# A layer norm moved into the node-weight stage, another norm moved behind the next row's early work, and the heads' factors made between the input norm's steps

### What is the reference?

```python
h = max(layernorm(x), 0)                       # block 0: node-specific weights
A_stack = [I, A, 2 A@A - I]
w = einsum('nd,dkio->nkio', embedding, weight);  b = einsum('nd,do->no', embedding, bias)
x = x + einsum('bnki,nkio->bno', einsum('knm,bmc->bnkc', A_stack, h), w) + b
h = max(layernorm(x), 0)                       # block 1: A+I scaled by degree on both sides, then W
x = x + einsum('bnd,kd->bnk', einsum('bmd,nm->bnd', h, A_hat), W)
h = max(layernorm(x), 0)                       # block 2: 8 masked attention heads and an output attention
x = x + attention_heads(h, adj, Wh, bh, W_out, b_out)
h = max(layernorm(x), 0)                       # block 3: two graph products, each with a weight and a relu
x = x + relu(A @ relu(A @ h @ W0) @ W1)
```

### What was edited?

- In `prepare`, TensorE waits for the four small loads that its factors need, not for all; ScalarE makes the factors of the heads after steps 3 and 4 of the input norm (of steps 0 to 5) instead of after it. The rows of adj are waited for where graph product "0" stages them, and that product is unrolled.
- In `node_weights`, rows 1 to 7 are staged for the transposes by transfers from tile to tile instead of four ScalarE copies, into one tile instead of two; the weights' high parts are made on VectorE; the bias is added by GpSimd in each pair, not by one VectorE instruction over all of `res` ahead; the loops are unrolled.
- `layernorm("1")` is gone: its steps are done by tile in `node_weights`, those of row t-1 during row t (its scaling by degree and splits during rows t+1 and later), and the last row's behind the loop.
- In `MixNorm` the norm's VectorE steps of a row come after the early work and the split of the row that follows.

```diff
+                    for k in range(2):
+                        sp.dma_start(w1_rows[:, k, :], l1_w).then_inc(early_in, 16)
+                    sp.dma_start(wh_rows[:], wh.rearrange("h c d -> c h d")).then_inc(early_in, 16)
+                    sp.dma_start(bh_rows[:], bh).then_inc(early_in, 16)
+
+                    def load_adj(k):
+                        for t in ADJ_TILES[k]:
+                            sp.dma_start(adjs[:, t, :], adj[t * P:(t + 1) * P, :]).then_inc(adj_in[k], 16)
+
+                    load_adj(0)
                     sp.dma_start(emb_s[:], emb.rearrange("(t p) d -> p t d", p=P)).then_inc(loaded, 16)
-                    for k in range(2):
-                        sp.dma_start(w1_rows[:, k, :], l1_w).then_inc(loaded, 16)
-                    sp.dma_start(wh_rows[:], wh.rearrange("h c d -> c h d")).then_inc(loaded, 16)
-                    sp.dma_start(bh_rows[:], bh).then_inc(loaded, 16)
                     for k in range(2):
                         sp.dma_start(w_heads[k * C:(k + 1) * C, :, 0:HID], wh.rearrange("h c d -> c h d")).then_inc(loaded, 16)
                     sp.dma_start(w_heads[:, :, HID + 2:], w_out.rearrange("(h d) o -> d h o", d=P)).then_inc(loaded, 16)
@@ -241,18 +254,14 @@
                         for k in range(2):
                             sp.dma_start(bd3[k * C:(k + 1) * C, layer, k * C:(k + 1) * C],
                                         l3_w.rearrange("(l f g) -> l f g", l=2, f=C)[layer]).then_inc(loaded, 16)
-                    for t in range(T):
-                        sp.dma_start(adjs[:, t, :], adj[t * P:(t + 1) * P, :]).then_inc(adj_in, 16)
-                    sp.wait_ge(adj_in, 16 * T)
-                    sp.wait_ge(loaded, 16 * SMALL)
-                    for sem in x_in:
-                        sp.wait_ge(sem, 16 * PER_CHUNK)
+                    for k in (1, 2):
+                        load_adj(k)
...
+                    def factors(k):
+                        if k == 3:
+                            a.wait_ge(pe_done, 1)
...
+                            ins.then_inc(act_done, 1)
+                        elif k == 4:
+                            a.wait_ge(pe_done, 4)
...
+                    ln.scalar(a, factors)
...
-                    pe.wait_ge(loaded, 16 * SMALL)
+                    pe.wait_ge(early_in, 16 * EARLY)
...
-                    def stage(t, u):
+                    def stage(t, u, again=False):
+                        if degrees and not again:
+                            k = min(t // 2, 2)
+                            a.wait_ge(adj_in[k], 16 * len(ADJ_TILES[k]))
...
+        class TileNorm:
...
+            def centre(self, v, t):
+                total, mean = self.stat[:, t, 0], self.stat[:, t, 1]
+                nc.vector.tensor_reduce(total, res[:, t], AX.X, ALU.add).then_inc(self.total_ok, 1)
+                v.wait_ge(self.total_ok, self.past + t + 1)
+                nc.vector.tensor_scalar(mean, total, 1.0 / C, None, ALU.mult).then_inc(self.mean_ok, 1)
+                v.wait_ge(self.mean_ok, self.past + t + 1)
+                nc.vector.tensor_tensor(act[:, t], res[:, t], mean.unsqueeze(2).to_broadcast([P, B, C]),
+                                        ALU.subtract).then_inc(self.centred, 1)
+
+            def variance(self, v, t):
+                v.wait_ge(self.squared, self.past + t + 1)
+                nc.vector.tensor_reduce(self.stat[:, t, 2], self.square[:, t % self.slots], AX.X, ALU.add)\
+                    .then_inc(self.var_ok, 1)
+
+            def scale(self, v, t):
+                rstd = self.stat[:, t, 4]
+                v.wait_ge(self.rooted, self.past + t + 1)
+                nc.vector.reciprocal(rstd, self.stat[:, t, 3]).then_inc(self.rstd_ok, 1)
+                v.wait_ge(self.rstd_ok, self.past + t + 1)
+                nc.vector.scalar_tensor_tensor(out=act[:, t], in0=act[:, t], scalar=0.0,
+                                               in1=rstd.unsqueeze(2).to_broadcast([P, B, C]), op0=ALU.max,
+                                               op1=ALU.mult).then_inc(self.act_ok, 1)
+
+            def squares(self, a, t):
+                a.wait_ge(self.centred, self.past + t + 1)
+                if t >= self.slots:
+                    a.wait_ge(self.var_ok, self.past + t + 1 - self.slots)
+                nc.scalar.activation(self.square[:, t % self.slots], act[:, t], ACT.Square).then_inc(self.squared, 1)
+
+            def root(self, a, t):
+                a.wait_ge(self.var_ok, self.past + t + 1)
+                nc.scalar.activation(self.stat[:, t, 3], self.stat[:, t, 2], ACT.Sqrt, scale=1.0 / C,
+                                     bias=tiny[:, 0:1]).then_inc(self.rooted, 1)
+
         class MixNorm(Mix):
 
...
             def vector_late(self, v, t, u):
+                if t >= 1:
+                    v.wait_ge(self.mix_used, t + 1)
+                    self.norm.centre(v, t - 1)
+                if t >= 2:
+                    self.norm.variance(v, t - 2)
+                if t >= 3:
+                    self.norm.scale(v, t - 3)
                 Mix.vector_late(self, v, t, u)
-                self.centre(v, t)
-                if t >= 1:
-                    self.variance(v, t - 1)
-                if t >= 2:
-                    self.scale(v, t - 2)
 
             def vector_last(self, v):
-                self.scale(v, T - 2)
-                self.variance(v, T - 1)
-                self.scale(v, T - 1)
-                v.wait_ge(self.act_ok, T)
-
+                v.wait_ge(self.mix_used, T + 1)
+                self.norm.centre(v, T - 1)
+                self.norm.variance(v, T - 2)
+                self.norm.scale(v, T - 3)
+                self.norm.variance(v, T - 1)
+                self.norm.scale(v, T - 2)
+                self.norm.scale(v, T - 1)
+                v.wait_ge(self.norm.act_ok, self.norm.past + T)
 
...
+                    sp.dma_start(bias_rows[:], l0_b).then_inc(bias_in, 16)
+                    for t in range(1, T):
+                        sp.wait_ge(turned_ok, 4 * t)
+                        sp.dma_start(node_a[:, :, 0, :], act[:, t]).then_inc(moved, 16)
+                        sp.dma_start(node_a[:, :, 1, :], y1[:, t]).then_inc(moved, 16)
+                        sp.wait_ge(turned_ok, 4 * t + 2)
+                        for k in range(2):
+                            sp.dma_start(node_a[:, :, k, :], y2[:, t]).then_inc(moved_b, 16)
...
+                    def scale_rows(t):
+                        a.wait_ge(norm.act_ok, norm.past + t + 1)
+                        nc.scalar.activation(y1[:, t], act[:, t], ACT.Copy, scale=dinv[:, t:t + 1]).then_inc(y_ok, 1)
+                        a.wait_ge(y_ok, t + 1)
+                        nc.scalar.activation(high[:, t], y1[:, t], ACT.Copy).then_inc(y_high, 1)
+
+                    nc.scalar.activation(node_a[:, :, 0, :], act[:, 0], ACT.Copy)
+                    nc.scalar.activation(node_a[:, :, 1, :], y1[:, 0], ACT.Copy).then_inc(staged, 1)
+                    a.wait_ge(turned_ok, 2)
+                    for k in range(2):
+                        ins = nc.scalar.activation(node_a[:, :, k, :], y2[:, 0], ACT.Copy)
+                    ins.then_inc(staged, 1)
+                    stage_emb(0)
                     for which in range(2):
+                        split_high(0, which)
+                    nc.scalar.activation(std[:], deg[:], ACT.Sqrt, bias=ones[:, 0:1]).then_inc(std_ok, 1)
+                    a.wait_ge(bias_ps, 1)
+                    nc.scalar.activation(bias, prod[1][:, 0].rearrange("p (t o) -> p t o", t=T), ACT.Copy)\
+                        .then_inc(bias_ok, 1)
+                    a.wait_ge(dinv_ok, 1)
+                    for t in range(T):
+                        for unit in range(UNITS):
+                            scale_late(t, unit)
+                            if unit == 0 and t < T - 1:
+                                wait_apart(a, prod_used, UNITS * t + 2)
+                                wait_apart(a, scaled_ok, UNITS * t + 2)
+                                stage_emb(t + 1)
+                            if unit == 1 and t >= 2:
+                                scale_rows(t - 2)
+                            if unit in (2, 4) and t < T - 1:
+                                split_high(t + 1, unit // 2 - 1)
+                            if unit == 3 and t >= 1:
+                                norm.squares(a, t - 1)
+                            if unit == 6 and t >= 1:
+                                norm.root(a, t - 1)
+                    norm.squares(a, T - 1)
+                    scale_rows(T - 2)
+                    norm.root(a, T - 1)
+                    scale_rows(T - 1)
...
+                                    pe.wait_ge(moved, 32 * (t + 1))
+                                    pe.wait_ge(high_ok, 4 * t + 2)
+                                    turn(turned_a)
                                 if unit == 3:
-                                    turn(node_b, turned_b)
```

(193 more changed lines are left out.)

250 lines of the change are left out of this document (66 added, 184 removed).

### What does the profiler show before the change?

How to read it: one execution, slowest core, us unless ns; L and a number is a source line. 1 busy time by engine, 2 the same in 40 slices (tenths; PEclk the granted TensorE clock), 3 DMA queues, 4 the chain that set the end, 5 groups by cost and what they waited for, 6 DMA issues and landing times. The chain is left out here.

```text
span 2658.9 us, 47264 instructions
## 1 busy us (share of the span) xinstructions
PE 2441.4 (92%) x14481; PEld 1484.1 (56%) x14481; DVE 2196.5 (83%) x3307; ACT 1886.6 (71%) x3509; POOL 601.3 (23%) x637
## 2 busy tenths in 40 slices
PE   4989947799999999999999999999999997999499
PEld 4779945455555455555545555545555553555277
DVE  5245565899999999999989999999999995999622
ACT  4346652688787788888778878877787875888443
POOL 1026620311121212121121211111121212344300
PEclk9989978899999999999999999999999998999799
DMA  4000000001111110101001011100010101000001
GB/s 114 0 17 0 0 4 28 17 16 21 21 20 21 22 21 18 24 17 24 17 22 20 17 25 17 24 18 21 20 21 21 20 21 44 1 0 0 0 0 32
DMA packets 64899, 51.17 MB, mean 19 GB/s; under 512 B 44488, under 2 KB 46032, under 8 KB 64592
## 3 DMA queue, kind: packets, MB, share of 16 engines
q1 hardware_dynamic: 64720, 48.99, 8.4%
HBM read 44.51 MB, written 4.46 MB: 18 GB/s over the span
## 5 line engine op out<-in xcount | busy, mean ns | idle before, releaser
L1108 ACT ACTIVATE scoreh<-scoreh,lowh 128x1024 f32<-128x1024 f32 x513 | 590.9, 1152 | 235.8 <-DVE lowh L1095 213.5
L1085 DVE TENSOR_TENSOR scoreh<-s_psh,adjs 128x1024 f32<-128x1024 f32 x514 | 624.6, 1215 | 50.4 <-PE s_psh L1055 36.7
L1095 DVE CUSTOM_DVE_ANT_0 scoreh<-scoreh,zeroh 128x1024 f32<-128x1024 f32 x513 | 654.6, 1276 | 0.0
L1065 PE MATMUL turnedh<-ident,scoreh 128*128 128x128 f32 x4096 | 564.9, 281 | 19.5 <-ACT prob_th L1118 13.8
L1118 ACT ACTIVATE prob_th<-turnedh 128x512 f32<-128x512 f32 x1024 | 550.8, 591 | 21.4 <-PE turnedh L1065 19.5
L1065 PEld LDWEIGHTS turnedh<-ident,scoreh 128*128 128x128 f32 x4096 | 439.7, 141 | 214.2 <-issue 136.5
L1075 PE MATMUL o_psh<-prob_th,valuesh 128*64 128x512 f32 x2064 | 499.5, 605 | 0.0
L1354 POOL TENSOR_TENSOR cat<-cat,positive 128x512 f32<-128x512 f32 x130 | 166.4, 1280 | 1010.4 <-ACT positive L1307 1010.4
L1090 DVE TENSOR_SCALAR zeroh<-scoreh 128x1024 f32<-128x1024 f32 x514 | 366.5, 713 | 0.1
L1055 PE MATMUL s_psh<-v_hh,xx_hh 64*128 64x512 f32 x1030 | 260.0, 501 | 11.9 <-issue 8.8
L1055 PEld LDWEIGHTS s_psh<-v_hh,xx_hh 64*128 64x128 f32 x1030 | 96.7, 184 | 303.6 <-issue 192.2
(11 more groups left out here) (229 smaller groups left out, 3905.9 us busy)
## 6 DMA issues: line engine op xcount, KB each, us to landing
rinv_rows<-rinv_line SPq DMA_DIRECT2D x129, 256.0 KB, 4.0
adjs<-in_adj SPq DMA_DIRECT2D x8, 512.0 KB, 7.2
rinv_line<-rinvh SPq DMA_DIRECT2D x129, 2.0 KB, 1.4
res<-in_x SPq DMA_DIRECT2D x8, 256.0 KB, 5.0
res_kept<-res SPq DMA_DIRECT2D x8, 256.0 KB, 2.0
res_again<-res_kept SPq DMA_DIRECT2D x1, 2048.0 KB, 7.9
out<-res_again SPq DMA_DIRECT2D x8, 256.0 KB, 2.6
w_heads<-in_L_gnn_Wh SPq DMA_DIRECT2D x2, 256.0 KB
```

The costliest lines, as they stand in the source:

```text
L1065: ins = nc.tensor.transpose(self.turned[k][:, m * P:(m + 1) * P], self.score[:, j % 4, c:c + P], ident[:])
L1085: nc.vector.tensor_tensor(self.score[:, j % 4, :], self.s_ps[j % 2][:], adjs[:, j, :], ALU.mult)\
L1095: nc.vector.tensor_tensor_reduce(self.score[:, j % 4, :], self.score[:, j % 4, :], self.zero[:, j % 2, :], 1.0, 3.0e38, ALU.add, ALU.min, ...
L1108: nc.scalar.activation(self.score[:, j % 4, :], self.score[:, j % 4, :], ACT.Exp, scale=-1.0, bias=self.low[:, slot, j:j + 1], accum_out=s ...
```

### How long did it take before?

| | |
|---|---|
| Time, median of 3 runs | 2659.04 us (2658.44 to 2659.37) |
| The profiled execution | 2660.74 us, its span 2658.9 us |
| Busy: TensorE matmul | 2441.4 us, 92% |
| Busy: VectorE, ScalarE, GpSimd | 2196.5, 1886.6, 601.3 us |
| TensorE busy, 100 to 200 us | 20.00, 20.00, 16.53, 11.18, 20.00 us of each 20 |
| TensorE busy, 320 to 480 us | 19.76, 0.00, 3.98, 20.00, 18.07, 17.23, 10.16, 6.82 us of each 20 |

### What did the forecast say?

The prediction took TensorE to set the time, with four stretches in which it waits. Gains of 21 + 9.5 + 4 + 1 less 4 for the loop gave 31.5 us, hence 2627.5 us, range 2616 to 2641.

### Did it help?

The kernel now needs 1.5% less time.

The changed kernel takes 2620.43 us, the median of 4 runs (2615.69 to 2622.43), against 2659.20 us for the kernel before (4 runs, 2658.44 to 2660.34): 38.8 us less, a ratio of 0.9851 with a 95% interval of 0.9834 to 0.9868. The profiled execution took 2622.04 us, its span is 2620.2 us.

A forecast was written before the change was run, and what follows sets the result against it.

The forecast's parts named there:

- The gap: Between node weights and third graph product: TensorE's 36 us wait for the second norm becomes 15 us, gain 21 us.
- The third product: Third graph product: seven rows lose their 1.38 us wait for the node tile behind VectorE's norm steps, gain 9.5 us.
- The node weights' first product: Start of the node weights, at 170.79 us before: 4 us sooner through weights split on VectorE and less staging.
- the earlier start of the first graph product: First product's start, at 40.66 us before: 1 us gained, as the factors' matmuls stand before the last chunk's split.
- The loop: Node weights' loop: 0.5 us a row charged, 4 us, for added GpSimd and VectorE work and slightly late staging transfers.
- GpSimd's idle time would be nearly used up: Node weights' loop: bias add, low split and VectorE's excluding norm instructions use nearly all of GpSimd's 38.9 us idle.
- The strongest way to be slower: Node weights: transfers and GpSimd both fall behind, each of eight rows grows by 5 us, time 2668 us.

### Why was the prediction right, and where its sizes were off?

The forecast was 31.5 us faster, 2627.5 us with a range of 2616 to 2641; the kernel became 38.8 us faster, 2620.4 us. The main cause of the measured outcome is that TensorE no longer stands still for two norms: the gap between the node weights and the third product fell from 36.3 to 15.9 us, and the third product from 82.0 to 68.2 us. Each was shown by undoing it alone: with the second norm in a block of its own the gap was 36.4 us again and the kernel took 2637.5 us; with the third norm's steps behind their own row again the product took 81.7 us and the kernel 2634.2 us.

- *The gap, forecast 21 us, measured 20.3.* The forecast added up the chain of one tile: sums on GpSimd, mean, square, variance, root, scale, two copies, low part, start of the next block. These steps came in this order. The forecast calls their sum 15 us, but the terms that it lists give 14.1; it left out the 1.4 us from TensorE's last matmul to the first of the sums, and with them the terms give 15.5, where 15.9 was measured. So the closeness of the 15 is in part luck. Two steps were held by GpSimd on the way, the mean with 0.61 us instead of 0.17 and the scaling with 1.43 instead of 0.69.
- *The third product, forecast 9.5 us, measured 13.9: the term that was mis-sized.* The forecast took the wait of one middle row, 1.38 us, times seven. The kernel before had six waits for the node tile, of 0.54, 1.38, 1.39, 1.38, 2.22 and 4.99 us, 11.9 in all, and one of 1.90 us is left: 10.0 us. In the last two rows TensorE has no more transposes of adj to do, so the same chain on VectorE shows as a longer wait. In or just behind the last two of these waits the granted clock fell from 2.4 to 1.2 GHz, at 443.5 and 453.7 us. In a run with the old order and idle transposes of TensorE in these two waits it stayed at 2.4 GHz until after the last node transposes, and the product became 2.1 us shorter, 79.6 instead of 81.7 us. The Trainium skill, page "TensorE: Matmul & The Clock Gate", Part 1, says that TensorE runs at 1.2 GHz after it has idled and at 2.4 GHz when kept busy; that run agrees, with node transposes of 0.66 us instead of 1.12. Of the other 1.8 us, 0.6 stand in the last eight weight matmuls, 1.52 instead of 2.08 us; the rest is spread over the rows: a middle row became 1.6 us shorter though its wait was 1.4 us. No run takes these apart.
- *The node weights' first product, forecast 4 us sooner beside 1 us for the earlier start of the first graph product, measured 3.4 in all.* The 4 us were taken from the start at 170.79 us, which moves with that of the first graph product, so the forecast's sum counts that gain twice. The first graph product began 1.3 us sooner; with the factors of the heads made after the input norm again this was lost. The rest is 2.3 us, because VectorE stood idle until the weights had landed at 158.2 us and then had 9 us of splits before it. That is read from the trace, not tested.
- *The loop, forecast 4 us longer, measured 2.4.* The forecast named two causes, GpSimd and VectorE in each other's way and transfers a little late, and both are in the trace. The centring took 1.44 us on average beside GpSimd and 0.69 without it, and the 8-wide mean 0.72 instead of 0.17, while the reductions kept their 0.68. But TensorE has two units in store, and of all that only 0.6 us reached it; 1.8 us were two late transfers, which stayed (1.6 us) when the norm was taken out. The stretch at half clock at the start was longer, 5.4 instead of 3.0 us, and against it the last row has 16 transposes fewer; nothing isolates these two. That GpSimd's idle time would be nearly used up was wrong: 25.6 us are left of 38.9.
- *Not forecast: 3.1 us in the attention.* Its instructions are the same. What differs is short stretches at the lower clock. Each lies in or just behind a wait of TensorE of about 3 us, which stands at the same three places of the work in every execution; the clock fell there at 924.8, 1358.2 and 1795.2 us before, and at 886.2 and 1323.1 us after, but not at the third place. One such place before, with the clock down, and the third after, with the clock up:
```profile
1358.75 0.79 PE L1055 MATMUL s_psh<-v_hh,xx_hh 64*128 64x512 f32 x2 [3.06 <-issue]
```
```profile
1758.31 0.49 PE L1129 MATMUL s_psh<-v_hh,xx_hh 64*128 64x512 f32 x2 [3.16 <-issue]
```

Stretches of 50 us around the three places, before and then after:
```profile
900.00:950.00 50.00, 46.08 (x268) 24.60 (x264) 43.51 (x63) 36.06 (x65) 7.55 (x7) 0.97 0.10 20
1340.00:1390.00 50.00, 46.37 (x258) 24.16 (x257) 43.24 (x64) 34.98 (x63) 7.41 (x8) 0.93 0.08 18
1780.00:1830.00 50.00, 46.93 (x261) 25.14 (x261) 43.16 (x62) 36.64 (x65) 9.32 (x9) 0.93 0.08 19
```
```profile
865.00:915.00 50.00, 46.89 (x264) 25.44 (x264) 43.36 (x62) 35.92 (x66) 7.55 (x7) 0.93 0.05 18
1305.00:1355.00 50.00, 47.15 (x268) 24.98 (x267) 45.42 (x65) 36.97 (x68) 8.34 (x8) 0.97 0.07 18
1745.00:1795.00 50.00, 46.84 (x276) 24.73 (x274) 46.17 (x66) 39.57 (x71) 10.31 (x10) 1.00 0.08 18
```
The granted clock, the number behind the counts, is 0.97, 0.93, 0.93 before and 0.93, 0.97, 1.00 after; matching ScalarE's exponents one by one, the kernel after gains 1.8 us at the second place and 2.4 us at the third, and loses 1.2 us at the end of the heads. In the profiled execution with the third norm's steps put back all three were 1.00, and it gained 2.6, 3.0 and 2.8 us there. So these microseconds come and go with the execution; no run shows that the change causes them, and as far as the 38.8 us hold them they are luck. They may also explain much of the 7 us between the fastest and the slowest run of one kernel: of the four with the third norm's steps put back, the fastest, 2627.9 us, had a mean clock of 0.973 and the others, 2633.1 to 2635.7 us, had 0.968 to 0.969.

The 7.3 us by which the gain exceeded the forecast are 4.4 in the third product, 3.1 in the attention, 1.6 in the loop and 0.5 behind the third product, less 2.3 in the gap, the starts of the first product and of the node weights, and the first two products.

The strongest way to be slower, five microseconds more in each row of the node weights, did not come: the eight rows together grew by 2.4 us.

### What carries over to other kernels?

A norm that stands as a block between two stages of matmuls can be cut by tile into the stage before it, as long as the other engines have idle time there and TensorE has results in store; what remains is one tile's chain, and it can be summed from the rows. When a chain on another engine holds TensorE in each row, add up all its waits over the stage, the last rows first: there TensorE has less of its own work, waits longest, and may pay again in the clock. Differences below a few microseconds are read from the traces stage by stage, since the clock's short dips alone move the total by that much.

### What did the runs show of the hardware?

- VectorE and GpSimd hold each other up, by the kind of instruction. Beside GpSimd's adds, in the kernel after from 170 to 345 us (min/median/max in ns):
```profile
L671 DVE TENSOR_REDUCE stat<-res x8: 676/686/687, 196.8 to 344.6; 128x8 f32<-128x512 f32 x8
L673 DVE TENSOR_SCALAR stat<-stat x7: 645/654/895, 197.5 to 325.4; 128x8 f32<-128x8 f32 x7
L675 DVE TENSOR_TENSOR act<-res,stat x7: 691/1739/1744, 198.5 to 326.1; 128x512 f32<-128x512 f32 x7
```
The reduction is not touched; the 8-wide multiplication takes 170 ns when alone and 654 here; the centring, with two tiles as inputs, takes up to 1.05 us longer. It goes the other way too: beside the centring of 691 ns that began at 198.46 us, a GpSimd add took 1.27 us instead of 0.74. The Trainium skill, page "SBUF — State Buffer", section "Who interferes with whom", states that the two engines share a port pair which one instruction holds to its end, that an instruction with two SBUF inputs and a tensor_scalar can contend, and that tensor_reduce never does on trn2; these three rows agree.
- In the attention TensorE waits about 3 us at three places (2.75, 3.06 and 3.01 us in the kernel before), and the granted clock fell to its lower level for a few microseconds in or just behind each of these waits, at 924.8, 1358.2 and 1795.2 us. The same waits don't always bring it down: in the kernel after it fell with the first two (3.11 and 2.85 us) and not with the third (3.16 us), and in the profiled execution with the third norm's steps put back with none (2.89, 3.07 and 2.78 us). Each fall cost up to 3 us. Over the 50 us around them TensorE was busy for 46, so a mean over such a stretch hides them.
- In the third product of the kernel before the clock fell after a wait of 2.22 us and rose again 3.4 us later; with waits of 1.4 us in the rows ahead it had stayed up. After the change it fell at 422.0 us, behind waits of 1.90 and 0.69 us.
